# Routing four sequences at once with three row buffers, and the experts' first bias inside the first product

## Chip, core and metric

The kernel runs on one core of one Trainium2 chip. The core has five engines that work side by side: PE (TensorE, matmuls), DVE (VectorE), ACT (ScalarE), POOL (GpSimd, here above all the indirect DMAs) and SP (here the issuer of plain DMAs). They wait for each other by semaphores. The metric is the time of one execution on the device in microseconds (us), as the median of several runs.

## What is computed

A batch of 32 sequences of 256 tokens with 128 channels passes through one pre-norm layer: attention with a residual, then a mixture of experts with a residual.

```python
def attn(x):                       # after an outer layernorm without weights
    xn = layernorm(x) * ln_w + ln_b
    q, k, v = split(xn @ w_qkv)    # 8 heads of 8 channels
    q, k = l2norm(q), l2norm(k)
    a = softmax(causal(q @ k.T * 8.0))
    return (a @ v) @ w_out
def ffn(h):
    n = h * rsqrt(mean(h*h) + 1e-8) * norm_weight
    shared = relu(n @ sw1 + sb1) @ sw2 + sb2
    p = sigmoid(n @ router_w.T)                # 8 experts
    scores, idx = top_k(p, 2)
    w = scores / (sum(scores) + 1e-6)
    routed = sum_k w_k * (relu(n @ ew1[idx_k] + eb1[idx_k]) @ ew2[idx_k] + eb2[idx_k])
    return shared + routed
x = x + attn(layernorm(x))
x = x + ffn(layernorm(x))
```

The hidden width of each expert is 512. The kernel exploits that a token goes to two experts of eight: it sorts tokens by expert.

## The kernel before

**Rounds (to about 354 us).** A sequence is two tiles of 128 tokens. Each engine has a function `body` that does one round: for every step of the work it takes the sequence that is so many rounds old (`at(k)` gives sequence i - k). So five to seven sequences are under way at once, and the order of the lines in each `body` is the order in the engine's queue. The rounds 0 to 8 and the last seven are written out (`peeled`); between them runs a loop of two rounds per pass, in which semaphore waits and addresses come from registers. Steps of a sequence on DVE, in the order of rounds: `statistics_a`, `centre_a`, `qk_lengths`, `qk_normalise`, `qk_low`, `qk_evacuate` (the copy qkT, L944), `normalise_o`, `residual`, `statistics_f`, `centre_f` (zf), `z_low`, then the routing. `z` holds a sequence's normalised rows as two fp16 parts (high by ACT in `z_high`, low by DVE in `z_low`) plus two columns, token number and second expert. PE transposes `z` (`z_transposes`), ACT copies the result to `nT`, `route` makes the logits, ACT's `exp_logits` writes `el`.

**Routing.** `choose` (DVE, parts 1 to 8) makes the probabilities, the top two by `max` and `max_index`, the gates and `picks` (0 or 1 for each expert). PE's `ranks` (L529, L530) counts, by products with a triangle and a matrix of ones, how many tokens before this one went to the same expert; `picked` carries the sum of earlier tiles. `number` (DVE) turns this into a row number, and POOL's `send` writes each tile's rows twice by an indirect DMA into the buffer `sent_rows`. There are two `z` buffers, one sequence each. The bank of the rank products (`f_bank`) is also that of the x transposes and of `qkv`.

**Weights.** For each of nine experts (0 is the shared one) SP loads the raw weights (`load_raw`), ACT makes the fp16 high parts (`split_high`) and DVE the low parts (`split_low`); SP keeps them in DRAM. Three splits lie in the rounds 0 to 3, six in the shared expert's units.

**Shared expert (16 units) and expert slots (39).** A unit is 512 tokens. `up`: 12 products of 512 columns into four banks (three products stand for one of higher precision). ACT's `hidden` reads each bank twice, with relu and bias: to `hf` in fp32 (L793) and to `hT` high in fp16 (L794). DVE's `hidden_low` makes hT low = hf - hT high (L1128). `down`: 48 products of 128 columns. `output` (y, L1133) adds the second bias. PE does up(j), then down(j-1). Slots also load the rows (`load_rows`), transpose them and send the results by POOL. At the end, both results of a token are combined (`combine`).

Of the kernel before, what the change touches and what calls it, by code (L numbers as in the profile page):

```python
# [6 lines left out]
def preln_attention_moe(nc, x_in, ln_w, ln_b, w_qkv, w_out, norm_w, router_w,  # L7
# [16 lines left out]
    P = 128  # L24
# [23 lines left out]
    W1_ROW = HC * P + HC  # L48
    W2_ROW = HC * D + D
    SPARE_ROW = E * REGION  # L50
    SLOTS = TOPK * TOKENS // BLK + E - 1

    ctx = ExitStack()
    with ctx:
# [12 lines left out]
        expert_no = sb("expert_no", [P, E])  # L67
# [5 lines left out]
        nw_s = sb("nw_s", [P, 1])  # L73
# [36 lines left out]
        z = [sb(f"z{u}", [P, TPS, ROW]) for u in range(2)]  # L110
        nT = [sb(f"nT{u}", [P, 2, SEQ], fp16) for u in range(2)]

        el = [sb(f"el{u}", [P, TPS, E]) for u in range(2)]
        den, pr = sb("den", [P, TPS, E]), sb("pr", [P, TPS, E])
        top, topi = sb("top", [P, TPS, 8]), sb("topi", [P, TPS, 8], u32)
        topf = sb("topf", [P, TPS, TOPK])
        wsum, rw = sb("wsum", [P, TPS]), sb("rw", [P, TPS])
        chosen = [sb(f"chosen{u}", [P, TPS, TOPK, E]) for u in range(2)]
        picks = [sb(f"picks{u}", [P, TPS, E], fp16) for u in range(2)]
        picked = [sb(f"picked{u}", [P, TPS, E], fp16) for u in range(2)]  # L120
        rank, rank_k = sb("rank", [P, TPS, E]), sb("rank_k", [P, TPS, TOPK, E])
        row_f = sb("row_f", [P, TPS, TOPK])
        row_u = [sb(f"row_u{u}", [P, TPS, TOPK], u32) for u in range(2)]

        total16 = sb("total16", [P, E], fp16)
# [14 lines left out]
        hf = sb("hf", [P, HC, BLK])  # L140
# [21 lines left out]
        w_high_done, w_split_done = sems("w_high_done w_split_done")  # L162
# [8 lines left out]
        route_step, pick_step, picks_done, rank_psum, rank_read, rank_step, rows_done = sems("route_step pick_step picks_done rank_psum rank_read rank_step rows_done")  # L171
        rows_sent = [sem("rows_sent0"), sem("rows_sent1")]
        total_done, total_psum, table_step, table_done, filled = sems("total_done total_psum table_step table_done filled")
# [4 lines left out]
        ROUTE_STEPS, RANK_STEPS = 6, 2  # L178
# [15 lines left out]
        LAST_STEP = 7  # L194
        FIRST = LAST_STEP + 2 + LAST_STEP % 2
        ROUNDS = NSEQ + LAST_STEP

        EARLY = 3

        def rounds(eng, body, split=None, delay=0):  # L200

            def peeled(i):
                body(lambda k: [(i - k, (i - k) % 2)] if 0 <= i - k < NSEQ else [])
            for i in range(FIRST):
                peeled(i)
                if split is not None and 0 <= i - delay < EARLY:  # L210
                    split(i - delay)
            with eng.Fori(FIRST, NSEQ - 1, 2) as r:
                for v in range(2):
                    body(lambda k: [(r + (v - k), (v - k) % 2)])
            for i in range(NSEQ, ROUNDS):
                peeled(i)
# [55 lines left out]

        def row_parts(buf):

            return [buf[:, :, :].bitcast(fp16)[:, :, k * D:(k + 1) * D] for k in range(2)]

        CONSTS = 2
        SMALL = 16 * 6
# [4 lines left out]
        def _(sp):  # L283
            small = [(lnw_sb[:, :], ln_w.unsqueeze(1)), (lnb_sb[:, :], ln_b.unsqueeze(1)), (nw_sb[:, :], norm_w.unsqueeze(1)),
                     (wqkv_sb[:, :], w_qkv), (wout_sb[:, :], w_out), (rwT_sb[:, :], router_w)]
# [14 lines left out]
            def body(at):  # L300
# [12 lines left out]
            def load_raw(n):  # L313
# [6 lines left out]
                sp.dma_start(packed(n, u)[1][:, HC * D:], b2.partition_broadcast(P)).then_inc(raw_in[u], 16)  # L320

# [36 lines left out]
            def slot(i, u, w2=True, w1=True, rows=True):  # L358

                j = i + NB  # L360
                if w1:
                    e = expert_of(i + 2)
                    wait_apart(sp, h_done, (j + 1) * HC)
# [19 lines left out]
            for u in range(2):  # L383
                sp.wait_ge(rows_sent[u], 16 * TPS * TOPK * (NSEQ // 2))
# [36 lines left out]
        def _(pe):  # L421
# [81 lines left out]
            def z_transposes(s, u):  # L503
# [3 lines left out]
                for k, part in enumerate(row_parts(z[u])):  # L507
# [13 lines left out]
            def ranks(s, u):  # L521

                pe.wait_ge(picks_done, s + 1)
                through(pe, xnT_done, s + 4)
                if isinstance(s, int):
                    through(pe, qkn_done, s + 3)
                    through(pe, rank_read, s - 1)
                dst = f_bank[:, 0:TPS * E]
# [3 lines left out]
            def body(at):  # L532
# [37 lines left out]
            pe.wait_ge(total_done, 1)  # L570
            nc.tensor.matmul(bank[4][:, 0:E], ones16[:, :], total16[:, :], start=True, stop=True).then_inc(total_psum, 1)
# [74 lines left out]
        def _(act):  # L646
# [15 lines left out]
            def z_high(s, u):  # L662
                wait(act, rows_sent[u], in_turn(s, u, 16 * TPS * TOPK) - 16 * TPS * TOPK)
                wait(act, zT_psum, s - 1)
                act.wait_ge(z_done, s + 1)
                nc.scalar.copy(row_parts(z[u])[0], zf[:, :, :]).then_inc(z_high_done, 1)
# [584 lines left out]
```

## Time and profile before

| what | us |
|---|---|
| median of the runs | 727.76 (723.4 to 729.79, 3 runs) |
| the profiled execution's own time | 727.46 |
| its span, first to last instruction | 725.6 |
| rounds, to the first line of the slot table (L1103) | 0 to 353.7 |
| busy: PE, DVE, ACT, POOL | 584.3, 555.1, 543.0, 280.9 |

The mean granted clock of TensorE was 0.946. Busy shares are means over stages with different limits, so the stages have to be read apart. In the rows further down, a line gives the start, the duration, the engine, the line of the kernel, the operation with its output and inputs, and in brackets how long the engine was idle before and what ended that.

### The profile page before, as it was taken

To read this page: it belongs to the slowest core of one execution; us is meant where nothing else is said; L and a number is where in the kernel's file an instruction comes from. 1 tells how busy PE (TensorE), PEld (TensorE's weight loads), DVE (VectorE), ACT (ScalarE), POOL (GpSimd) and SP (SyncE) were. 2 spreads that over 40 slices of the span, in tenths; PEclk is the share of its full clock that TensorE was granted. 3 is DMA by queue.
4 is the path that set the end of the run, shared out by engine and by line. 5 is a ranking of instruction groups with operands and counts; after the bars stand their busy time and mean duration, and the time that the engine had idled before them with its cause. 6 is when DMAs were issued, how large, how long until landed. Compare 5 with 4: busy or idle time off the path is not lost.

```text
span 725.6 us, 22504 instructions
## 1 busy us (share of the span) xinstructions
PE 584.3 (81%) x6621; PEld 404.0 (56%) x6621; DVE 555.1 (77%) x2095; ACT 543.0 (75%) x1291; POOL 280.9 (39%) x317
## 2 busy tenths in 40 slices
PE   1798888888887888887599997999999999999000
PEld 0455555555555545554377775777777777777000
DVE  3578887888887888887788885888888878887276
ACT  3688777777886778785599995887888888886154
POOL 2013343334432443344400000566666666676300
PEclk9999999999999999999699999999999999999555
DMA  5101111111111111111662324576776677674598
GB/s 141 48 28 56 54 60 53 43 51 58 58 51 36 58 58 51 41 48 46 170 140 99 129 78 127 163 195 193 195 197 198 196 196 194 191 201 127 145 326 253
DMA packets 91345, 86.20 MB, mean 119 GB/s; under 512 B 9649, under 2 KB 72433, under 8 KB 91313
## 3 DMA queue, kind: packets, MB, share of 16 engines
q1 hardware_dynamic: 82224, 67.05, 33.7%
q0 software_dynamic: 9088, 18.76, 7.5%
q8 instruction: 15, 0.25, 0.1%
q14 instruction: 18, 0.14, 0.1%
HBM read 51.51 MB, written 30.07 MB: 112 GB/s over the span
## 4 chain that ended last, share of the span: by engine, by line
PE 51%; DVE 18%; issue 10%; ACT 9%; SPq 4%; DMA 4%; POOL 2%; DVEq 1%; ACTq 0%; POOLq 0%
PE bank L600 19%; PE bank L591 18%; PE bank L435 3%; ACT probs L653 3%; PE bank L479 3%; PE bank L448 3%; PE bank L581 2%; DVE qk L937 2%; SPq L400 2%; ACT nT L740 2%; DVE bn_f L883 2%; DVE topi L998 2%; DVE qkn L927 1%; DMA got<-out_rows 1%; PE bank L480 1%
## 5 line engine op out<-in xcount | busy, mean ns | idle before, releaser
L871 POOL DMA_INDIRECT out_rows<-y,dest x156 | 152.2, 976 | 168.7 <-DVE y L1133 129.6
L856 POOL DMA_INDIRECT sent_rows<-z,row_u x128 | 124.2, 970 | 229.3 <-DVE row_u L1034 199.7
L1128 DVE TENSOR_TENSOR hT<-hf,hT 128x512 f16<-128x512 f32 x220 | 150.8, 691 | 52.4 <-ACT hT L794 44.8
L793 ACT ACTIVATE hf<-bank,w_in 128x512 f32<-128x512 f32 x156 | 109.4, 701 | 44.4 <-PE bank L591 43.4
L653 ACT ACTIVATE probs<-bank 128x384 f32<-128x384 f32 x256 | 110.9, 489 | 1.3 <-PE bank L466 1.3
L600 PE MATMUL bank<-w_in,hT 128*128 128x128 f16 x1872 | 110.9, 219 | 1.0 <-issue 1.0
L591 PE MATMUL bank<-xsT,w_in 128*128 128x512 f16 x468 | 109.1, 383 | 1.1 <-DVE xsT L1144 1.1
L794 ACT ACTIVATE hT<-bank,w_in 128x512 f16<-128x512 f32 x156 | 110.0, 705 | 0.0
L600 PEld LDWEIGHTS bank<-w_in,hT 128*128 128x128 f16 x1872 | 106.2, 98 | 1.4 <-issue 1.2
L591 PEld LDWEIGHTS bank<-xsT,w_in 128*128 128x128 f16 x468 | 44.5, 99 | 48.6 <-issue 2.2
L479 PE MATMUL bank<-probs,vx 128*32 128x256 f32 x512 | 62.2, 399 | 0.0
L793 ACT ACTIVATE hf<-bank,sw_sb 128x512 f32<-128x512 f32 x64 | 46.7, 730 | 6.3 <-PE bank L591 5.5
L457 PE MATMUL bank<-mask_low,mask_scale 128*128 128x256 f16 x256 | 49.6, 275 | 2.1 <-DVE qkT L944 0.6
L794 ACT ACTIVATE hT<-bank,sw_sb 128x512 f16<-128x512 f32 x64 | 47.0, 734 | 0.0
L805 ACT ACTIVATE got<-got,gates 128x128 f32<-128x128 f32 x64 | 20.4, 389 | 35.0 <-DMA got<-out_rows 35.0
L600 PEld LDWEIGHTS bank<-sw_sb,hT 128*128 128x128 f16 x768 | 44.1, 98 | 3.7 <-DVE hT L1128 0.4
L529 PE MATMUL bank<-picks,before 128*128 128x16 f16 x32 | 5.9, 183 | 49.9 <-DVE picked L1016 49.9
L591 PE MATMUL bank<-nT_all,sw_sb 128*128 (+1 forms) x192 | 45.7, 389 | 0.1
L600 PE MATMUL bank<-sw_sb,hT 128*128 128x128 f16 x768 | 45.5, 219 | 0.0
L480 PE MATMUL bank<-probs,vx 128*32 128x128 f32 x512 | 40.1, 280 | 0.0
L464 PE MATMUL bank<-qkT 32*128 32x256 f16 x256 | 36.5, 278 | 0.0
L480 PEld LDWEIGHTS bank<-probs,vx 128*32 128x32 f32 x512 | 27.2, 113 | 15.2 <-issue 1.1
(150 smaller groups left out, 1092.8 us busy)
## 6 DMA issues: line engine op xcount, KB each, us to landing
w_in<-w_parts SPq DMA_DIRECT2D x39, 320.0 KB
xs<-sent_rows SPq DMA_DIRECT2D x39, 260.0 KB
w_in<-w_parts SPq DMA_DIRECT2D x39, 258.0 KB
got<-out_rows SPq DMA_DIRECT2D x32, 256.0 KB, 4.5
x_all<-in_L_attn_x_dram SPq DMA_DIRECT2D x32, 128.0 KB
nT_all<-nT SPq DMA_DIRECT2D x32, 128.0 KB
out_dram<-x_all SPq DMA_DIRECT2D x16, 256.0 KB, 4.3
w_parts<-w_in SPq DMA_DIRECT2D x8, 320.0 KB, 2.6
```

The lines of the kernel that those rows point to most:

```text
L457: nc.tensor.matmul(dst[:, 0:2 * P].rearrange("p (b n) -> p b n", b=2), mask_scale[:, :], mask_low[:, :].unsqueeze(1).broadcast_to((P, 2, P ...
L464: nc.tensor.matmul(dst[:, 0:3 * P].rearrange("p (b n) -> p b n", b=3)[:, 0:3:2, :], qkT[rows, 1, 0, g, :], qkT[rows, 0, :, g, :], start=Fa ...
L479: nc.tensor.matmul(dst, vx[u][:, 0, 2 * k + hh, :], p[:, 0:3:2, :], start=True, stop=False)
L480: mm = nc.tensor.matmul(dst[:, 1, :], vx[u][:, 1, 2 * k + hh, :], p[:, 1, :], start=False, stop=True)
L591: mm = nc.tensor.matmul(bank[c][:, :], high_low(w1, HC * P, w)[:, c * P:(c + 1) * P], rows[k], start=(m == 0), stop=(m == 2))
L600: mm = nc.tensor.matmul(bank[4 + u][:, t * D:(t + 1) * D], hT[u][:, k, c, t * P:(t + 1) * P], high_low(w2, HC * D, w)[:, c * D:(c + 1) * D ...
L653: ins = nc.scalar.activation(probs[k][:, hh, :], s_bank[k % 2][hh][:, 0:3 * P], ACT.Exp, scale=SIM / QKS ** 2)
L793: nc.scalar.activation(hf[:, c, :], bank[c][:, :], ACT.Relu, bias=bias)
L794: nc.scalar.activation(hT[u][:, 0, c, :], bank[c][:, :], ACT.Relu, bias=bias).then_inc(h_done, 1)
L856: nc.gpsimd.indirect_dma_start(out=sent_rows, out_offset=bass.IndirectOffsetOnAxis(ap=row_u[u][:, t, k:k + 1], axis=0), in_=z[u][:, t, :], ...
L871: nc.gpsimd.indirect_dma_start(out=out_rows, out_offset=bass.IndirectOffsetOnAxis(ap=dest[u][:, t:t + 1], axis=0), in_=y[u][:, t, :], in_o ...
L1128: nc.vector.tensor_tensor(hT[u][:, 1, c, :], hf[:, c, :], hT[u][:, 0, c, :], ALU.subtract).then_inc(h_low_done, 1)
```

## The change

*Routing by groups.* `choose`, `ranks`, `number` and `send` work on a group of four sequences (`GS = 4`, eight tiles, `GT`). Their parts run only in some rounds: `group(k)` yields a group where the round is k rounds past its first sequence. Parts 1 to 8 of `choose` run in round 4g + 9, parts 9 to 15 in 4g + 10, `ranks` in PE's round 4g + 10, `number` in DVE's round 4g + 12. `max` and `max_index` handle one tile only; they are replaced by a maximum over the 8 experts, a comparison, a product with a falling row (`from_last`) and a second maximum that picks the first of equals, and the same again for the second expert. `ranks` has nine products instead of two per sequence. There are three `z` buffers of a whole group. All rounds (41 instead of 39) are written out; the loop is gone.

*Bias inside the first product.* The last of the 128 normalised channels follows from the others, since they have mean zero. So the last column of zf becomes the constant 1 (`centre_f` writes 127 columns), the last row of the first weights becomes the bias, and the last weight row is subtracted from all others. For this SP loads that row, spread over 127 partitions, and the bias, 512 elements of four bytes, to one partition; ACT scales (`w_last`), DVE folds. `hidden` then has one pass per bank, and DVE takes the low part from PSUM.

```diff
-            with eng.Fori(FIRST, NSEQ - 1, 2) as r:
-                for v in range(2):
-                    body(lambda k: [(r + (v - k), (v - k) % 2)])
-            for i in range(NSEQ, ROUNDS):
-                peeled(i)
+            for i in range(ROUNDS):
+                in_round(i)
                 if split is not None and 0 <= i - delay < EARLY:
                     split(i - delay)
...
+                for lo, hi in ((0, 112), (112, D - 1)):
+                    sp.dma_start(w1_last[u][lo:hi, :, :], w1[D - 1, :, 1:H1].partition_broadcast(hi - lo)).then_inc(raw_in[u], 16)
+                sp.dma_start(w1_last[u][D - 1:D, :, :], w1[:, :, 0].rearrange("p c -> c p").unsqueeze(0)).then_inc(raw_in[u], 16)
...
-                through(pe, rank_read, s - 4)
+                wait(pe, rank_read, (s - RANK_ROUND + 1) // GS + 1)
...
+            def ranks(g, u):
+
+                pe.wait_ge(picks_done, g + 1)
+                wait(pe, carry_done, g)
+                through(pe, xnT_done, g * GS + RANK_ROUND - 1)
+                through(pe, qkn_done, g * GS + RANK_ROUND - 2)
+                wait(pe, rank_read, g)
+                dst = f_bank[:, 0:GT * E]
                 nc.tensor.matmul(dst, before[:, :], picks[u][:, :, :].rearrange("p t e -> p (t e)"), start=True, stop=False)
-                nc.tensor.matmul(dst, ones16[:, :], picked[u][:, :, :].rearrange("p t e -> p (t e)"), start=False, stop=True).then_inc(rank_psum, 1)
+                for t in range(GT - 1):
+                    later = GT - 1 - t
+                    nc.tensor.matmul(f_bank[:, (t + 1) * E:GT * E].rearrange("p (t e) -> p t e", e=E), ones16[:, :],
+                                     picks[u][:, t:t + 1, :].broadcast_to((P, later, E)), start=False, stop=False)
+                nc.tensor.matmul(dst.rearrange("p (t e) -> p t e", e=E), ones16[:, :], carry[u][:, :].unsqueeze(1).broadcast_to((P, GT, E)),
+                                 start=False, stop=True).then_inc(rank_psum, 1)
...
-                for s, u in at(5):
-                    ranks(s, u)
                 for s, u in at(3):
                     pv(s, u, 3)
                 for s, u in at(2):
                     qk_transposes(s)
+                for g, u in group(RANK_ROUND):
+                    ranks(g, u)
                 for s, u in at(1):
                     qkv(s)
...
-                    wait(pe, h_done, (j - 1) * HC + (c + 1))
+                    wait(pe, h_low_done, (j - 1) * HC + (c + 1))
...
-                wait(act, rows_sent[u], in_turn(s, u, 16 * TPS * TOPK) - 16 * TPS * TOPK)
-                wait(act, zT_psum, s - 1)
+                wait(act, rows_sent[s // GS % ZG], s // GS // ZG * 16 * GT * TOPK)
...
+                    nc.scalar.activation(w1_last[u][:, :, :], w1_last[u][:, :, :], ACT.Copy, scale=last_s[:, :]).then_inc(w_last_done, 1)
...
+                    act.wait_ge(w_folded, n + 1)
+                    nc.scalar.copy(high_low(w1, HC * P, 0).rearrange("p (c h) -> p c h", c=HC), w1_last[u][:, :, :]).then_inc(w_high_done, 1)
...
-                    nc.scalar.activation(hf[:, c, :], bank[c][:, :], ACT.Relu, bias=bias)
-                    nc.scalar.activation(hT[u][:, 0, c, :], bank[c][:, :], ACT.Relu, bias=bias).then_inc(h_done, 1)
+                    nc.scalar.activation(hT[u][:, 0, c, :], bank[c][:, :], ACT.Relu).then_inc(h_done, 1)
...
-                    nc.vector.tensor_tensor(hT[u][:, 1, c, :], hf[:, c, :], hT[u][:, 0, c, :], ALU.subtract).then_inc(h_low_done, 1)
+                    nc.vector.scalar_tensor_tensor(hT[u][:, 1, c, :], bank[c][:, :], 0.0, hT[u][:, 0, c, :], ALU.max, ALU.subtract).then_inc(h_low_done, 1)
```

Three places in the order of instructions. First DVE in the second half of a round in the loop, from the first choice of a sequence on. Before:

```order
L994 MAX top<-pr 128x8 x2
L184 REGISTER_ALU
L998 MAX_INDEX topi<-top,pr 128x8 x2
L999 SCALAR_TENSOR_TENSOR wsum<-top 128x2
L184 REGISTER_ALU
L1001 CAST topf<-topi 128x4
L1002 RECIPROCAL rw<-wsum 128x2
L184 REGISTER_ALU
L1004 TENSOR_TENSOR chosen<-expert_no,topf 128x32
```

Eleven more rows of routing and registers follow before the round ends. Now the same place in a round of the first choice (4g + 9):

```order
L1017 TENSOR_SCALAR den<-el 128x64
L895 BN_STATS bn_a<-x_all 128x6 x2
L1020 RECIPROCAL pr<-den 128x64
L901 BN_AGGR mv_a<-bn_a 128x2 x2
L1002 TENSOR_REDUCE top<-pr 128x8
L1004 TENSOR_TENSOR equal<-pr,top 128x64
L1006 TENSOR_TENSOR ordered<-equal,from_last 128x64
L1008 TENSOR_REDUCE place<-ordered 128x8
L969 TENSOR_TENSOR x_all<-x_all,bank 128x256
L1010 TENSOR_TENSOR chosen<-ordered,place 128x8x8
```

The sequence's own operations (bn_a, mv_a, x_all) stand in the same order; routing stands between them once in four rounds, with 64 elements, and the register rows are gone.

Second, DVE at the start of a round, around the numbers. Before, in the loop:

```order
L937 TENSOR_TENSOR qk<-qkn,qk 128x16x16
L937 TENSOR_TENSOR qk<-qkn,qk 128x32x8
L184 REGISTER_ALU
L1016 TENSOR_TENSOR picked<-picked,chosen 128x8
L912 REGISTER_ALU
L902 ISA
L902 TENSOR_SCALAR zf<-x_all,mv_f,rstd_f 128x128
L902 ISA
L902 TENSOR_SCALAR zf<-x_all,mv_f,rstd_f 128x128
L1022 TENSOR_TENSOR rank<-bank,region_row 128x16
L1026 TENSOR_TENSOR rank_k<-chosen,rank 128x32
L963 TENSOR_TENSOR z<-zf,z 128x2x128
```

Now, in round 4g + 12:

```order
L949 TENSOR_TENSOR qk<-qkn,qk 128x16x16
L949 TENSOR_TENSOR qk<-qkn,qk 128x32x8
L1050 TENSOR_TENSOR rank<-bank,region_row 128x64
L914 TENSOR_SCALAR zf<-x_all,mv_f,rstd_f 128x127 x2
L1054 TENSOR_TENSOR rank_k<-chosen,rank 128x128
L975 TENSOR_TENSOR z<-zf,z 128x2x128
L956 COPY qkT<-bank 128x1024
```

rank, which waits for PE's products, has moved ahead of zf.

Third, PE at the end of a round. Before:

```order
L529 MATMUL bank<-picks,before 128x16
L530 MATMUL bank<-picked,ones 128x16
L479 MATMUL bank<-probs,vx 32x2x128
L480 MATMUL bank<-probs,vx 32x128
L479 MATMUL bank<-probs,vx 32x2x128
L480 MATMUL bank<-probs,vx 32x128
L448 MATMUL bank<-ident,qk 128x128 x8
L435 MATMUL bank<-wqkv_sb,xnT 128x192 x2
```

Now, in PE's round 4g + 10:

```order
L457 MATMUL bank<-ident,qk 128x128 x8
L538 MATMUL bank<-picks,before 128x64
L541 MATMUL bank<-picks,ones 128x56
L541 MATMUL bank<-picks,ones 128x48
L541 MATMUL bank<-picks,ones 128x40
L541 MATMUL bank<-picks,ones 128x32
L541 MATMUL bank<-picks,ones 128x24
L541 MATMUL bank<-picks,ones 128x16
L541 MATMUL bank<-picks,ones 128x8
L543 MATMUL bank<-carry,ones 128x64
L444 MATMUL bank<-wqkv_sb,xnT 128x192 x2
```

The rank products have moved from ahead of the last products with the probabilities to behind the transposes of qk, directly ahead of qkv, which uses the same bank.

## Rows read from the trace of the kernel before

**Rows 1.** Timeline of PE in shared expert and slots; busy time by windows (PE, PEld, DVE, ACT, POOL)

```profile
395.03 2.75 PE L591 MATMUL bank<-nT_all,sw_sb 128*128 x12
...
405.57 2.75 PE L591 MATMUL bank<-nT_all,sw_sb 128*128 x12
...
523.97 2.75 PE L591 MATMUL bank<-xsT,w_in 128*128 128x512 f16 x12
...
655.46 2.75 PE L591 MATMUL bank<-xsT,w_in 128*128 128x512 f16 x12
...
396.00:432.00 36.00, 36.00 (x418) 26.56 (x416) 31.20 (x52) 35.84 (x62) 0.00 (x0) 1.00 0.28 98
```

**Rows 2.** Who waited for whom: total us, times, longest

```profile
PE bank L529 <- DVE picked L1016: 49.9, 31, 2.9
```

**Rows 3.** Chain that ended last, a round of the loop: start us, us, link

```profile
248.46 0.38 DVE topi L998 x4
...
251.96 0.18 PE bank L529
```

**Rows 4.** The copy qkT (L944) on DVE: summary of its line, then its timeline

```profile
L944 DVE COPY qkT<-bank x32: 683/692/693, 24.0 to 331.2; 128x1024 f16<-128x1024 f16 x32
...
32.91 0.69 DVE L944 COPY qkT<-bank 128x1024 f16<-128x1024 f16 x1 [2.50 <-PE bank L448]
41.29 0.68 DVE L944 COPY qkT<-bank 128x1024 f16<-128x1024 f16 x1
...
69.30 0.69 DVE L944 COPY qkT<-bank 128x1024 f16<-128x1024 f16 x1
78.78 0.69 DVE L944 COPY qkT<-bank 128x1024 f16<-128x1024 f16 x1 [0.22 <-PE bank L448]
...
273.81 0.69 DVE L944 COPY qkT<-bank 128x1024 f16<-128x1024 f16 x1 [0.32 <-PE bank L448]
...
293.99 0.69 DVE L944 COPY qkT<-bank 128x1024 f16<-128x1024 f16 x1 [0.32 <-PE bank L448]
```

**Rows 5.** Timeline of the round without routing, DVE and PE

```profile
38.05 0.42 DVE L957 TENSOR_TENSOR x_all<-x_all,bank 128x256 f32<-128x256 f32 x1 [1.05 <-PE bank L500]
...
39.88 0.60 DVE L902 TENSOR_SCALAR zf<-x_all,mv_f,rstd_f 128x128 f32<-128x128 f32 x2
40.02 0.61 PE L448 MATMUL bank<-ident,qk 128*128 128x128 f16 x8 [0.26 <-issue]
```

**Rows 6.** Groups by shape, DVE: busy us, mean ns, idle before

```profile
L1128 DVE TENSOR_TENSOR hT<-hf,hT 128x512 f16<-128x512 f32 x220 | 150.8, 691 | 52.4 <-ACT hT L794 44.8 <-issue 6.9
...
L1133 DVE SCALAR_TENSOR_TENSOR y<-bank,w_in 128x512 f32<-128x512 f32 x39 | 27.0, 692 | 0.4
...
L991 DVE RECIPROCAL pr<-den 128x16 f32<-128x16 f32 x32 | 7.7, 240 | 0.2
...
L1013 DVE TENSOR_TENSOR picks<-chosen 128x16 f16<-128x16 f32 x32 | 5.4, 169 | 0.0
...
L1002 DVE RECIPROCAL rw<-wsum 128x2 f32<-128x2 f32 x32 | 5.1, 159 | 0.0
```

**Rows 7.** Timeline of POOL, a second send of a sequence

```profile
257.29 0.97 POOL L856 DMA_INDIRECT sent_rows<-z,row_u  x1 [0.31 <-issue]
```

**Rows 8.** Timeline of DVE at the end of the rounds

```profile
349.63 0.18 DVE L985 TENSOR_SCALAR den<-el 128x16 f32<-128x16 f32 x1 [1.67 <-ACT el L744]
...
353.73 0.17 DVE L1103 TENSOR_TENSOR fill_row<-bank,region_row 128x8 int32<-128x8 f32 x1 [0.28 <-PE bank L571]
```

**Rows 9.** Timeline of ACT at the start

```profile
10.41 0.72 ACT L677 ACTIVATE sw_sb<-w_raw,nw_s 128x512 f16<-128x512 f32 x1 [8.35 <-DMA sw_sb<-in_L_ffn_sb_dram]
```

**Rows 10.** DMA queues: packets, MB, share of 16 engines

```profile
q1 hardware_dynamic: 82224, 67.05, 33.7%
```

**Rows 11.** Timeline of SP's queue and of ACT in the shared expert

```profile
401.95 0.43 SPq L320 DMA_DIRECT2D w_in<-in_L_ffn_eb_dram  x1
...
411.08 0.77 ACT L677 ACTIVATE w_in<-w_raw,nw_s 128x512 f16<-128x512 f32 x1
```

More of the change, by code:

```diff
@@ L47, in preln_attention_moe @@
     ROW = D + 2
-    W1_ROW = HC * P + HC
+    W1_ROW = HC * P
     W2_ROW = HC * D + D
@@ L109, in preln_attention_moe @@
         zf = sb("zf", [P, TPS, D])
-        z = [sb(f"z{u}", [P, TPS, ROW]) for u in range(2)]
+        z = [sb(f"z{v}", [P, GT, ROW]) for v in range(ZG)]
         nT = [sb(f"nT{u}", [P, 2, SEQ], fp16) for u in range(2)]
[L113 to L125, printed above, removed]
+        el = [sb(f"el{u}", [P, GT, E]) for u in range(2)]
+        den, pr, pr_left = (sb(n, [P, GT, E]) for n in ("den", "pr", "pr_left"))
+        top, place = sb("top", [P, GT, TOPK]), sb("place", [P, GT, TOPK])
+        equal, ordered = sb("equal", [P, TOPK, GT, E]), sb("ordered", [P, TOPK, GT, E])
+        wsum, rw = sb("wsum", [P, GT]), sb("rw", [P, GT])
+        chosen = [sb(f"chosen{u}", [P, GT, TOPK, E]) for u in range(2)]
+        picks = [sb(f"picks{u}", [P, GT, E], fp16) for u in range(2)]
+        carry = [sb(f"carry{u}", [P, E], fp16) for u in range(2)]
+        group_sum = sb("group_sum", [P, E])
+        rank, rank_k = sb("rank", [P, GT, E]), sb("rank_k", [P, GT, TOPK, E])
+        row_f = sb("row_f", [P, GT, TOPK])
+        row_u = [sb(f"row_u{u}", [P, GT, TOPK], u32) for u in range(2)]
         fill_row = sb("fill_row", [P, E], i32)
@@ L506, in z_transposes @@
                 dst = b_bank[:, :].bitcast(fp16)
-                for k, part in enumerate(row_parts(z[u])):
+                for k, part in enumerate(row_parts(group_rows(z, s))):
                     for t in range(TPS):
@@ L568, in _ @@
             rounds(pe, body)
-            pe.wait_ge(total_done, 1)
-            nc.tensor.matmul(bank[4][:, 0:E], ones16[:, :], total16[:, :], start=True, stop=True).then_inc(total_psum, 1)
+            pe.wait_ge(rank_read, GROUPS)
+            pe.wait_ge(carry_done, GROUPS)
+            nc.tensor.matmul(bank[4][:, 0:E], ones16[:, :], carry[GROUPS % 2][:, :], start=True, stop=True).then_inc(total_psum, 1)
             def row_transposes(i, u):
@@ new lines, in choose @@
+                if part == 8:
+                    dve.wait_ge(route_step, steps + 7)
+                    nc.vector.scalar_tensor_tensor(pr_left[:, :, :], chosen[u][:, :, 0, :], -2.0, pr[:, :, :], ALU.mult, ALU.add).then_inc(route_step, 1)
+                if 9 <= part <= 13:
+                    first_of_equals(g, u, 1, part - 9)
+                if part == 11:
+                    nc.vector.scalar_tensor_tensor(wsum[:, :], top[:, :, 0], W_EPS, top[:, :, 1], ALU.add, ALU.add).then_inc(el_read, 1)
@@ new lines, in choose @@
+                if part == 15:
+                    dve.wait_ge(picks_done, g + 1)
+                    nc.vector.reduce_sum(group_sum[:, :], picks[u][:, :, :].rearrange("p t e -> p e t"), AX.X).then_inc(carry_step, 1)
+                    dve.wait_ge(route_step, steps + 14)
+                    nc.vector.tensor_tensor(gates[:, g * GT:(g + 1) * GT, :], top[:, :, :], rw[:, :].unsqueeze(2).broadcast_to((P, GT, TOPK)), ALU.mult)
+                    dve.wait_ge(carry_step, g + 1)
+                    wait(dve, rank_psum, g)
+                    nc.vector.tensor_tensor(carry[1 - u][:, :], carry[u][:, :], group_sum[:, :], ALU.add).then_inc(carry_done, 1)
@@ L1041, in body @@
                 for s, u in at(6):
                     centre_f(s)
-                for s, u in at(7):
-                    number(s, u, 1)
-                    number(s, u, 2)
+                for g, u in group(RANK_ROUND + 2):
+                    number(g, u, 2)
+                for g, u in group(CHOOSE_ROUND + 1):
+                    choose(g, u, 9)
                 for s, u in at(6):
                     z_low(s, u)
+                for g, u in group(CHOOSE_ROUND + 1):
+                    choose(g, u, 10)
@@ L1048, in body @@
                 for s, u in at(4):
                     qk_evacuate(s)
+                for g, u in group(RANK_ROUND + 2):
+                    number(g, u, 3)
                 for s, u in at(2):
                     centre_a(s)
-                for s, u in at(7):
-                    number(s, u, 3)
-                    number(s, u, 4)
+                for g, u in group(RANK_ROUND + 2):
+                    number(g, u, 4)
+                for g, u in group(CHOOSE_ROUND + 1):
+                    choose(g, u, 11)
```

255 lines of the change are left out of this document (137 added, 118 removed).

## The prediction

> **What bounds the kernel now.** I read the page first, then the waits, then the chain of waits inside one round, then the timeline of DVE. The program has four stages: rounds of attention and routing (to about 354 us), the shared expert, the expert slots (to about 671 us) and the combination.
>
> In the shared expert two units take 405.57 - 395.03 = 10.54 us, and a slot 5.72: (655.46 - 523.97)/23 [rows 1]. A unit on PE is 12 products of 512 columns and 48 of 128 columns, a slot has 8 transposes more, and the timeline shows them end to end: PE bounds both stages. ACT and DVE have idle time in them. What the second half of the change takes off ACT there (the four hf operations of a unit) is off the path.
>
> The rounds are different. PE stands still before the rank products, 49.9 us in 31 times [rows 2], and the chain that ended last passes through the routing on DVE (topi is a link) to that product [rows 3]. The heartbeat of a round is the copy qkT: 32 of them from 24.0 to 331.2 us, so 307.2 us for 31 intervals. In the loop two rounds take 293.99 - 273.81 = 20.18 us, 10.09 each. The 21 intervals from 78.78 to 293.99 take 215.2, and 21 x 10.09 is 211.9: the remaining 3.3 us belong to a few longer rounds, and I keep them. One interval holds a whole round of attention and no routing: 32.91 to 41.29, 8.38 us [rows 4]. So routing each sequence, with the loop's register work, costs 1.71 us per round on the path. That is the prize.
>
> **The change, part by part.**
>
> *Routing by groups.* The routing operations of a sequence leave three rounds of four. Their places in the chain close up and the round falls to 8.38 us; the nT copy and the route products are missing from that interval, but in the next round they fit without moving the exp behind them. The loop of two rounds becomes written-out code, so waits are against constants; that gain is inside the same 8.38, which comes from a written-out round. Floor: 31 x 8.38 = 259.8 us.
>
> What a group adds back, in its four rounds:
> - Round c (first choice). Before the residual DVE idles 1.05 us [rows 5]. Into this go den, pr and four dependent steps. An operation of 16 elements takes 169 ns, and with 64 I take 0.22 to 0.24; each dependent one starts about when the one before it ends. A reciprocal goes from 159 ns at 2 elements to 240 at 16 [rows 6], 5.8 ns each, so 0.52 us at 64. They fill the gap and pass it by about 0.4; pr_left adds 0.05. I take 0.45.
> - Round c+1: equal sits between z_low and the copy qkT, 0.13 to 0.15; the others fall into the waits for z, rsum and qkn and into the same 1.05 us. I take 0.15. Seven such pairs of rounds lie in the 31 intervals: 7 x 0.6 = 4.2 us.
> - Round c+3 is the new wait. PE now makes the rank products after the transposes of qk, and DVE waits for them ahead of centre_f, where before it ran centre_f at once. The transposes start at 40.02 and take 0.61 [rows 5]. Nine products of at most 64 columns cost at most what these eight of 128 columns do; I take 0.5. Release 0.15, rank 0.24 less overlap: centre_f (zf) starts near 41.4 instead of 39.88, 1.5 us late. Queued behind it on DVE are z_low and qkT, and PE waits for both before the next scores; qkv waits for rank_read too, but only 1.2 us, beside it. Bounds: nothing (if the round has other slack) and 2.0. Six lie in the 31 intervals: 9.0 us.
>
> With the same 3.3 us for longer rounds and 0.5 for the first interval, which PE's start sets (8.9 before): 259.8 + 4.2 + 9.0 + 3.3 + 0.5 = 276.8 instead of 307.2, a gain of 30.4 us.
>
> POOL sends 16 rows of a group in one burst. A send follows the one before by 1.27 us [rows 7], so a burst takes 20.3 us of the about 36 us of four rounds. The third buffer of rows gives five rounds between the numbers of a group and the first write of its successor in that buffer: nothing waits.
>
> *The tail.* From the last el to the first line of the table the path was 353.73 - 349.63 = 4.1 us [rows 8]. Now den, pr and the chain of 12 further steps to picks take 0.24 + 0.52 + 12 x 0.25 = 3.8, products with release 0.9, rank and the three steps of the numbers, which DVE runs ahead of the table, 1.2: 5.9 us, +1.8. The last rounds have less routing in them, -1.0. Sum +0.8, and I would not be surprised by 0 or 3.
>
> *The start.* ACT begins with the first weights at 10.41 us, when their last load has landed; it stood idle 8.35 us for it [rows 9]. Now two small loads stand ahead and three follow it: five issues of about 0.46 us, 2.3. The last moves 512 elements of four bytes, and no row has such packets; q1 spent 33.7% of 16 x 725.6 us on 82,224 packets, 47.6 ns each [rows 10]. Spread over 16 engines that is 1.5 us, over four 6.1, on one 24.4. Each split moreover becomes two ping-pongs of ACT and DVE and one 512-element pass more: about 0.9 us, three times. The start thus costs from 2.3 + 1.5 less what was idle anyway, about 4, to 12; I take 7, near four engines with part of it hidden.
>
> The page DMA: Bandwidth & Descriptors of the Trainium skill (section on why a DMA increments its semaphore by 16) says that the number of engines is the largest number up to 16 that divides the slowest dimension on both sides, and that is 4 here. With it the load takes the 6.1 us, with a full spread 1.5, and the sum would be 3 us lower. No row of before has a load of this kind.
>
> *The shared expert and the slots.* hT's low part is now max(bank, 0) - high straight from PSUM. The old one takes 691 ns, and the same form from PSUM (y) 692 [rows 6]: no difference. PE gives the bank back only after DVE's pass, one pass later than after ACT's, but ACT saves a pass before it, and a chunk is wanted again 5.3 us later. During the splits DVE is busy 31.20 of 36 us [rows 1], 9.1 of the 10.54 of two units; the fold adds 0.7 net of the bias copy, 9.8: it still fits, narrowly. If it did not, each microsecond too much would cost one per split, six times. The raw loads of an expert follow the one before at 401.95 (its last issue), and ACT takes them at 411.08 [rows 11]. Three more issues leave 7.8 us; at four engines the last needs about 2.3 + 6.1 = 8.4, late by 0.6 at most, which the idle time of ACT hides. I take 0 for both stages, bounds -0.6 (ACT's shorter last unit) and +6. The combination is untouched.
>
> **Sum.** Span: 725.6 - 30.4 + 0.8 + 7 - 0.6 = 702.4. The profiled execution took 1.9 us more than its span (727.46), so 704.3; its time is 0.3 below the median of the runs, 727.76. I say 704.5.
>
> **Rivals.**
> 1. *Less is won.* A written-out round with routing per sequence took 78.78 - 69.30 = 9.48 us [rows 4]. If the bursts and the wait for the ranks use the room up, a mean of 9.4 gives 291 for the intervals, 15.8 won, and 719. For it: three operations on ACT and DVE are close to each other everywhere. Against: 8.38 is measured. Chance 0.14.
> 2. *More is won.* The wait in c+3 costs nothing because the chain through ACT ends later, and the start costs only 4: 692. For it: DVE's idle spots; against: the 1.5 us are a plain sequence of dependent steps. Chance 0.13.
> 3. *Slower: the four-byte loads come late.* One per expert, six of them inside the shared expert, where ACT's queue holds the hidden operations behind the wait. With lateness L per expert the cost is 6L and the start grows too. On four engines it decides at 69 ns a packet (L = 3.3, 23 us gone); at 47.6 it does not. If one engine carries all 512, the last lands 24.4 + 2.3 us after its issue, 19 late: 6 x 19 = 114, and 18 more at the start, near 835. For it: the packets' price and spread are in no row. Against: two known prices have to be off. Chance 0.08.
>
> The rest, 0.65, is the forecast.
>
> **How the numbers follow.** Range: downwards rival 2, 692. Upwards the start at 12 (+5), late loads (+6), the group's costs doubled (+4) and rival 1's 719: 722. About 0.12 lies above, 0.06 below. A measurement of this kernel tells about 1% from no change, so the limits are 720.5 and 735. Faster by over 1%: the forecast, rival 2 and somewhat over half of rival 1, 0.86. Within 1%: 0.06. Slower: rival 3, 0.08.
>
> **What would show it.** Heartbeat of qkT: about 8.4 us in rounds without a group's work, 8.8 in c, 8.5 in c+1, near 9.9 in c+3, with DVE idle before rank and PE's idle time before the rank products gone. First qkT near 31 us. Units and slots unchanged at 5.27 and 5.72, ACT half as busy there. It is wrong if the plain rounds do not come near 8.4 (another chain binds), or if ACT waits for raw loads between 330 and 420 us.

## The result and the profile after

| | before | after |
|---|---|---|
| median of the runs, us | 726.06 (723.4 to 729.79, 4 runs) | 697.35 (696.24 to 698.38, 4 runs) |
| profiled span, us | 725.6 | 696.6 |
| first copy qkT | 23.98 | 29.94 |
| 31 intervals of qkT | 307.2 | 271.1 |
| last qkT to the first shared product | 22.4 | 23.0 |
| from there to the end | 372.0 | 372.6 |

The ratio is 0.959, 95% interval 0.9561 to 0.9619: 4.1% faster. Of the 29.0 us of span the rounds gave 36.1, the start took 6.0 back, and the two stretches behind the rounds 0.6 each.

The timeline of DVE after, the line of the copy qkT (start, duration; in brackets the idle time before and what ended it). It answers to [rows 4]:

```profile
29.94 0.69 DVE L956 COPY qkT<-bank 128x1024 f16<-128x1024 f16 x1 [1.20 <-PE bank L457]
37.92 0.69 DVE L956 COPY qkT<-bank 128x1024 f16<-128x1024 f16 x1 [1.47 <-PE bank L457]
...
63.22 0.68 DVE L956 COPY qkT<-bank 128x1024 f16<-128x1024 f16 x1
71.69 0.68 DVE L956 COPY qkT<-bank 128x1024 f16<-128x1024 f16 x1
80.37 0.68 DVE L956 COPY qkT<-bank 128x1024 f16<-128x1024 f16 x1
88.83 0.68 DVE L956 COPY qkT<-bank 128x1024 f16<-128x1024 f16 x1
98.36 0.68 DVE L956 COPY qkT<-bank 128x1024 f16<-128x1024 f16 x1
...
301.01 0.68 DVE L956 COPY qkT<-bank 128x1024 f16<-128x1024 f16 x1
```

Read the differences: 8.47 is a plain round, 8.68 the round with the first choices of a group, 8.46 plain or with the second choices, 9.53 the round with the rank. This pattern of four comes six times within the 31 intervals (later 8.52, 8.75 to 8.93, 8.52 to 8.61, 9.59); the last three are 8.79, 8.65 and 8.31.

Who waited for whom, after (total us, times, longest), beside [rows 2]:

```profile
DVE rank L1050 <- PE bank L543: 6.5, 7, 1.0
PE bank L538 <- DVE picks L1032: 4.2, 1, 4.2
ACT w_last L691 <- DMA w_last<-in_L_ffn_sw_dram: 12.0, 1, 12.0
```

PE's 49.9 us before the rank products are down to 4.2, all of it in the tail; in their place DVE waits 0.98 us for the rank six times within the intervals, and 0.60 us once behind them. ACT waits for raw weights once, at the start, and nowhere in the shared expert. The round with the rank, DVE and PE:

```profile
96.81 0.22 DVE L1050 TENSOR_TENSOR rank<-bank,region_row 128x64 f32<-128x64 f32 x1 [0.98 <-PE bank L543]
96.95 0.59 DVE L914 TENSOR_SCALAR zf<-x_all,mv_f,rstd_f 128x127 f32<-128x127 f32 x2
```

```profile
95.93 0.61 PE L457 MATMUL bank<-ident,qk 128*128 128x128 f16 x8
96.38 0.19 PE L538 MATMUL bank<-picks,before 128*128 128x64 f16 x1
96.40 0.32 PE L541 MATMUL bank<-picks,ones 128*128 128x56 f16 x7
96.58 0.19 PE L543 MATMUL bank<-carry,ones 128*128 128x64 f16 x1
97.18 0.89 PE L444 MATMUL bank<-wqkv_sb,xnT 128*128 128x192 f32 x4 [0.41 <-DVE rank L1050]
```

The shared expert: the timeline of PE and the busy time by windows (PE, PEld, DVE, ACT, POOL, then granted clock, DMA share, GB/s), beside [rows 1]; the second window lies in the slots:

```profile
371.47 2.75 PE L606 MATMUL bank<-nT_all,sw_sb 128*128 x12
376.74 2.75 PE L606 MATMUL bank<-nT_all,sw_sb 128*128 x12
382.01 2.75 PE L606 MATMUL bank<-nT_all,sw_sb 128*128 x12
```

```profile
367.00:403.00 36.00, 36.00 (x417) 26.50 (x415) 32.05 (x52) 21.61 (x37) 0.00 (x0) 1.00 0.37 113
416.00:642.00 226.00, 225.65 (x2687) 170.01 (x2685) 179.44 (x426) 92.53 (x155) 144.00 (x149) 0.99 0.64 182
```

Two units still take 10.54 us. ACT went from 35.84 of 36 us to 21.61, and nothing became faster for it, because PE has no gap.

Between the last rounds and the shared expert both kernels run at the lower level of TensorE's clock: the mean granted clock is 0.51 from 343 to 357 us before and 0.50 from 310 to 327 us after (1.2 GHz), in stretches in which PE is busy less than half of the time.

### The profile page after: what moved, and what is told of

It is laid out like the page before. It is cut to its first block, busy times and chain, and to the rows that moved or that the text cites. A ratio compares the mean times of both kernels' runs of the same rounds, so it can differ in the third digit from the quotient of the medians.

```text
span 696.6 us, 20355 instructions
## 1 busy us (share of the span) xinstructions
PE 577.0 (83%) x6629; PEld 397.1 (57%) x6629; DVE 510.6 (73%) x1565; ACT 416.3 (60%) x1080; POOL 281.0 (40%) x315
## 4 chain that ended last, share of the span: by engine, by line
PE 57%; DVE 13%; ACT 11%; issue 7%; SPq 6%; DMA 3%; POOL 2%; ACTq 0%; POOLq 0%; DVEq 0%
PE bank L615 19%; PE bank L606 19%; PE bank L466 4%; ACT probs L668 4%; DVE zf L914 3%; PE bank L473 3%; PE bank L596 2%; SPq L409 2%; DVE qkT L956 2%; PE bank L496 2%; POOL out_rows L883 2%; PE bank L488 2%; ACT z L680 2%; ACT qk L706 1%; DMA got<-out_rows 1%
## 5 line engine op out<-in xcount | busy, mean ns | idle before, releaser
L808 ACT ACTIVATE hT<-bank 128x512 f16<-128x512 f32 x220 | 131.3, 597 | 176.6 <-PE bank L606 168.7
L871 POOL DMA_INDIRECT sent_rows<-z,row_u x128 | 125.8, 983 | 220.6 <-DVE row_u L1063 183.7
L1182 DVE SCALAR_TENSOR_TENSOR hT<-bank,hT 128x512 f16<-128x512 f32 x220 | 141.6, 685 | 19.1 <-ACT hT L808 19.1
L488 PE MATMUL bank<-probs,vx 128*32 128x256 f32 x512 | 56.1, 389 | 0.0
L1198 DVE COPY xsT<-bank 128x1024 f16<-128x1024 f16 x39 | 26.9, 691 | 17.5 <-PE bank L596 17.5
L489 PE MATMUL bank<-probs,vx 128*32 128x128 f32 x512 | 38.5, 273 | 0.0
L1257 DVE SCALAR_TENSOR_TENSOR x_all<-got,gates,x_all 128x128 f32 (+1 forms) x64 | 18.2, 348 | 19.8 <-DMA got<-out_rows 19.8
L1187 DVE SCALAR_TENSOR_TENSOR y<-bank,w_in 128x512 f32<-128x512 f32 x39 | 26.9, 691 | 7.1 <-PE bank L615 5.0
L969 DVE TENSOR_TENSOR x_all<-x_all,bank 128x256 f32<-128x256 f32 x32 | 13.4, 419 | 25.5 <-PE bank L509 25.5
```

Of the source, the lines that this page charges most:

```text
L488: nc.tensor.matmul(dst, vx[u][:, 0, 2 * k + hh, :], p[:, 0:3:2, :], start=True, stop=False)
L489: mm = nc.tensor.matmul(dst[:, 1, :], vx[u][:, 1, 2 * k + hh, :], p[:, 1, :], start=False, stop=True)
L808: nc.scalar.activation(hT[u][:, 0, c, :], bank[c][:, :], ACT.Relu).then_inc(h_done, 1)
L871: nc.gpsimd.indirect_dma_start(out=sent_rows, out_offset=bass.IndirectOffsetOnAxis(ap=row_u[u][:, t, k:k + 1], axis=0), in_=z[g % ZG][:, t ...
L1182: nc.vector.scalar_tensor_tensor(hT[u][:, 1, c, :], bank[c][:, :], 0.0, hT[u][:, 0, c, :], ALU.max, ALU.subtract).then_inc(h_low_done, 1)
L1187: nc.vector.scalar_tensor_tensor(y[u][:, :, :], bank[4 + u][:, :].rearrange("p (t d) -> p t d", t=BT), WS ** -2, w2[:, HC * D:W2_ROW].unsq ...
```

## The experiments

**Theory.** The rounds were bound by the routing of each sequence and by the loop; the second half of the change only costs, at the start; the new price per group is DVE's wait for the rank. **Rivals.** The loop costs nothing and all is due to grouping; the relieved ACT pays for itself; the four-byte loads make the start long; qkv's bank, not DVE's wait, makes the rank round long.

| run | median | ratio, 95% interval | first qkT | 31 intervals |
|---|---|---|---|---|
| rounds written out only (e1) | 707.82 | 0.9746 (0.9705 to 0.9787) | 24.02 | 287.0 |
| groups only (e2) | 691.97 | 0.9527 (0.9481 to 0.9573) | 24.34 | 270.9 |
| bias half only (e3) | 729.76 | 1.0035 (1.0011 to 1.006) | 29.11 | 305.3 |
| contiguous row (e4) | 697.14 | 0.9592 (0.9547 to 0.9637) | 28.90 | 272.0 |
| ranks early (e5) | 693.24 | 0.9543 (0.9509 to 0.9577) | 29.43 | 268.6 |
| rank read late (e6) | 692.50 | 0.9534 (0.9492 to 0.9576) | 30.68 | 266.4 |
| groups, both moves (e7) | 686.15 | 0.9433 (0.9399 to 0.9467) | 24.19 | 264.7 |
| e7, splits later (e8) | 686.17 | 0.9456 (0.9415 to 0.9497) | 20.30 | 267.4 |
| two row buffers (e9) | 761.25 | 1.047 (1.0439 to 1.0501) | 30.15 | 336.3 |
| e7, groups of two (e10) | 686.81 | 0.9457 (0.9428 to 0.9487) | 23.58 | 264.7 |

Each ratio is against runs of the kernel before on the same chip.

**e1: the loop.**

```diff
-            for i in range(FIRST):
+            for i in range(ROUNDS):
                 peeled(i)
                 ...
-            with eng.Fori(FIRST, NSEQ - 1, 2) as r:
-                for v in range(2):
-                    body(lambda k: [(r + (v - k), (v - k) % 2)])
-            for i in range(NSEQ, ROUNDS):
-                peeled(i)
```

> The kernel before, with the rounds written out for every engine instead of a loop of two rounds; routing stays per sequence. Theory A (the loop and its waits against registers cost time on the path): a written-out round with routing took 9.48 us (78.78 - 69.30 in the trace of before), a looped one 10.09, so some 22 looped rounds give 13 to 14 us; if the longer rounds (3.3 us) go too, 17. Time 709 to 712 (ratio 0.976 to 0.981). Theory B (the rounds are bound by the routing chain alone, and the loop costs nothing): within 2 us of before. What stays to the changed kernel's 271.1 us for its 31 intervals is then due to the grouping.

Measured 707.82. A routed round is 9.31 or 9.32 us now, by its timeline of DVE:

```profile
97.22 0.69 DVE L939 COPY qkT<-bank 128x1024 f16<-128x1024 f16 x1
106.53 0.69 DVE L939 COPY qkT<-bank 128x1024 f16<-128x1024 f16 x1
```

The intervals lost 20.2 of the 36.1 us: 21 looped ones went from 10.09 to 9.32 (16 us), and the longer rounds (3.3) are gone. So more than half of what the rounds gained came with the loop's removal alone, and theory B falls. The routing chain still binds what is left, as the waits between 24 and 311 us say:

```profile
PE bank L524 <- DVE picked L1011: 28.6, 29, 1.0
```

The windows from 24 to 301 us, of before, e1 and after, in this order:

```profile
24.00:301.00 277.00, 232.04 (x2576) 148.19 (x2575) 221.38 (x1192) 214.79 (x658) 96.67 (x100) 0.98 0.15 49
```

```profile
24.00:301.00 277.00, 244.83 (x2770) 155.97 (x2772) 231.77 (x1287) 226.78 (x709) 104.60 (x108) 1.00 0.17 53
```

```profile
24.00:301.00 277.00, 251.08 (x2880) 158.04 (x2880) 205.19 (x842) 238.58 (x739) 94.46 (x96) 1.00 0.17 53
```

Before, one of the two longest rounds (109.14 to 120.45, 11.31 us) lay on a fall of the granted clock:

```profile
109.00:114.00 5.00, 4.96 (x52) 3.04 (x51) 3.99 (x20) 4.46 (x15) 1.93 (x2) 1.00 0.21 66
114.00:120.00 6.00, 4.03 (x46) 2.53 (x45) 4.32 (x26) 3.73 (x12) 1.93 (x2) 0.84 0.10 33
120.00:125.00 5.00, 4.86 (x46) 3.29 (x45) 3.36 (x14) 3.29 (x12) 1.86 (x2) 0.85 0.14 42
```

Within these windows it stood at 0.50, for some 3.5 us from 118 on, just behind a wait of PE for the routing (1.97 us, to 117.77). Eight other waits of 1.95 to 1.99 us in the loop were followed by no fall. e3, which keeps the loop, has two such rounds again (11.23 and 11.19 us), each with a fall behind such a wait. The two written-out kernels have a mean of 1.00 over this window. What the clock decides by, no run here tells.

**e2 and e3: the halves.** e2 keeps `up`, `hidden`, `load_raw` and both splits as before and takes all of the routing; e3 the reverse. The core of what e3 has and e2 lacks:

```diff
+                for lo, hi in ((0, 112), (112, D - 1)):
+                    sp.dma_start(w1_last[u][lo:hi, :, :], w1[D - 1, :, 1:H1].partition_broadcast(hi - lo))...
+                sp.dma_start(w1_last[u][D - 1:D, :, :], w1[:, :, 0]...)
-                    nc.scalar.activation(hf[:, c, :], bank[c][:, :], ACT.Relu, bias=bias)
```

> The changed kernel without the second half: routing by four sequences, but the bias of the first product as before (hf, four ACT operations more in each unit, no differences of weight rows, no extra loads). Theory A (the second half only costs, at the start): the first qkT back at about 24.0 us instead of 29.9, the 31 intervals near 271, shared expert and slots unchanged: 691 to 692, ratio 0.951. Theory B (the relieved ACT also helps in the slots or rounds, and pays for the start): 697 or more. ACT should be as busy in shared expert and slots as in the kernel before.

> The kernel before with only the second half of the change (bias inside the first product, differences of weight rows, their loads and splits). Theory A: the start is 6 us later (first qkT near 30 instead of 23.98) and nothing else moves: 732, ratio 1.008. Theory B (relieving ACT gains in the shared expert and the slots): at or under 726. Theory C (four-byte loads late inside the shared expert): 6 times the lateness on top, visible as ACT idle before the first pass of a split.

Measured 691.97 and 729.76. The groups alone have the whole gain in the intervals (270.9, the changed kernel 271.1); the second half costs 5.6 us at the start beside e2, 5.1 beside before. In e2's windows ACT is full again in the shared expert and doubled in the slots, and the stages are as long as after:

```profile
353.00:403.00 50.00, 48.80 (x565) 35.89 (x562) 42.21 (x70) 48.28 (x83) 0.00 (x0) 1.00 0.35 117
410.00:635.00 225.00, 223.98 (x2669) 168.73 (x2668) 181.61 (x423) 183.22 (x310) 147.07 (x148) 0.99 0.66 183
```

Theory A holds in e2. In e3 the time rose by 2.5 us (0.8 to 4.4 by the interval) where 6 were expected: in its profile 1.9 came back in the intervals (most looped rounds are 9.78 and 10.29 in turn, before 9.89 and 10.30) and 1.8 behind them. The changed kernel has no loop, and there this is not given back. Which operation shortened the looped rounds stays open.

**e4: the four-byte load.** The bias is left out of the first products; a contiguous weight row stands in its place.

```diff
-                sp.dma_start(w1_last[u][D - 1:D, :, :], w1[:, :, 0].rearrange("p c -> c p").unsqueeze(0))...
+                sp.dma_start(w1_last[u][D - 1:D, :, :], w1[D - 1:D, :, 1:H1])...
```

> The changed kernel, but the third new load of every expert reads one contiguous weight row in place of the bias (512 elements of four bytes, each apart in memory): same size, same place in the queue, same issues. The bias is left out of the first product, so the output differs. Theory A (prediction: four-byte packets over a few engines, 6.1 us against 1.5): the first pass of ACT starts 3 to 5 us earlier than 14.05 and the time falls by 3 or more, to 694. Theory B (the loads that stand before it, two of 65 KB and the broadcasts, land last; the four-byte load is hidden among them): the first pass of ACT moves by less than 1 us and the time by less than 1.

Measured 697.14, the first shared product at 324.0 us as after. ACT's first pass, after and in e4:

```profile
14.05 0.72 ACT L691 ACTIVATE w_last<-w_last,last_s 128x512 f32<-128x512 f32 x1 [11.98 <-DMA w_last<-in_L_ffn_sw_dram]
```

```profile
13.23 0.72 ACT L691 ACTIVATE w_last<-w_last,last_s 128x512 f32<-128x512 f32 x1 [11.15 <-DMA w_last<-in_L_ffn_sw_dram]
```

0.82 us, of which nothing reaches the end of the rounds: theory B in its size, but not in its reason, since the four-byte load was not hidden among the others. The contiguous load lands about as long after its issue (13.23 - 8.58 = 4.65) as the last load did before (10.41 - 5.83 = 4.58), and this load is all that differs, so the four-byte load was the last to land, at least 0.8 us behind a contiguous row in its place. It also held the queue up: SP's next issue took 2.25 us (at 8.69), in e4 0.44 (at 8.62), which no later stage felt.

**e5 and e6: the rank.** e5 moves `ranks` ahead of `qk_transposes` in PE's `body`, e6 moves `number(g, u, 1)` behind `centre_f` in DVE's.

```diff
+                for g, u in group(RANK_ROUND):
+                    ranks(g, u)
                 for s, u in at(2):
                     qk_transposes(s)
-                for g, u in group(RANK_ROUND):
-                    ranks(g, u)
```

> The changed kernel with PE's rank products of a group put ahead of the transposes of qk instead of behind them, nothing else. Theory A (the excess of round c+3, 1.07 us over a plain one, is DVE's wait for these products): they need only picks, long there, so they run while PE waits for DVE's low part of qk; DVE's idle time before rank (6.5 us in 7 times) falls under 1 us, round c+3 falls from 9.53 to about 8.7, the time by 5 to 6 us from 697.35, to 692 (ratio 0.952). Theory B (c+3 is long because qkv waits for rank to free its bank): rank is read earlier too, but the order of PE stays, and the round falls by under 0.3 us; the time by 2 at most.

> The changed kernel with DVE reading the rank after centre_f instead of before it; PE's order as in the changed kernel. Theory A (what is queued behind DVE's wait matters, above all centre_f): centre_f no longer waits, and takes 0.59 us out of the wait; c+3 falls to about 8.9 to 9.1, the time by 3 to 4 us, to about 694. Theory B (qkv's bank matters): rank comes later, qkv with it, c+3 stays at 9.5 or grows, the time is 697 or more.

Measured 693.24 and 692.50. Rank and centre_f, in e5 and then in e6:

```profile
96.58 0.22 DVE L1050 TENSOR_TENSOR rank<-bank,region_row 128x64 f32<-128x64 f32 x1 [0.42 <-PE bank L543]
96.73 0.59 DVE L914 TENSOR_SCALAR zf<-x_all,mv_f,rstd_f 128x127 f32<-128x127 f32 x2
```

```profile
96.65 0.60 DVE L914 TENSOR_SCALAR zf<-x_all,mv_f,rstd_f 128x127 f32<-128x127 f32 x2
97.58 0.23 DVE L1050 TENSOR_TENSOR rank<-bank,region_row 128x64 f32<-128x64 f32 x1 [0.33 <-PE bank L543]
```

In e5 the rank round fell from 9.53 to 8.97, and the wait stayed at 0.42, since PE begins the products only at 96.14, behind the last products with the probabilities. In e6 it fell to 8.79, though rank and qkv come as late in the round as in the changed kernel: 7.98 and 8.35 us behind the copy qkT in both (this copy starts at 88.83 after and at 89.60 in e6; all of e6 lies 0.7 us later from the first qkT on). So what is queued behind DVE's wait sets the length, and qkv's bank does not. My sizes were off by some 1 us each (too high for e5, too low for e6).

**e7 and e8: the best version.**

> Only the routing by groups (bias as in the kernel before), with both moves: rank products ahead of the transposes of qk, and rank read after centre_f. Expected from the sum of the parts: 691.97 - 6 = 686 (ratio 0.944); by theory B of the two runs before 690 or more.

> As the run before, and the first three weight splits one round later on ACT and on DVE. In the group-only kernel ACT stands idle 8.7 us for the raw weights at 10.79, while the statistics of the first sequence are there at 7.3; x could go on 3.5 to 4.5 us earlier. Theory A (the weights hold the first sequence up at the start): first qkT near 20 to 21 instead of 24.3, and the time 3 us lower than the run before, 683. Theory B (what the splits give up at the start they take in the fuller rounds that follow, or the next sequences' loads are not there): first qkT earlier, but the same gain back within the first four intervals, time 686.

e7 measured 686.15: 1.6% below the changed kernel and 5.7% below the kernel before. Its rank rounds are plain ones (100.07 - 91.60 = 8.47):

```profile
90.18 0.60 DVE L908 TENSOR_SCALAR zf<-x_all,mv_f,rstd_f 128x128 f32<-128x128 f32 x2
90.70 0.22 DVE L1042 TENSOR_TENSOR rank<-bank,region_row 128x64 f32<-128x64 f32 x1
91.60 0.68 DVE L950 COPY qkT<-bank 128x1024 f16<-128x1024 f16 x1
...
100.07 0.68 DVE L950 COPY qkT<-bank 128x1024 f16<-128x1024 f16 x1
```

e8 delays `split_high` on ACT and `split_low` on DVE by a round each. The first qkT comes 3.9 us earlier, the first interval is 10.8 instead of 8.0 us long, and the median is the same: theory B. On DVE a split now stands ahead of the low part of the second sequence's qk.

**e9: the third buffer.**

```diff
-    ZG = 3
+    ZG = 2
```

> The changed kernel with two row buffers instead of three. In the changed kernel the 16 sends of the first group run from 100.75 to 121.55 us, and the first write of the third group's rows stands at 114.58. Theory A (the third buffer is what lets the bursts lie beside the rounds): with two buffers ACT waits for the last send and its landing, about 7 to 9 us, and this for each of the six groups from the third on, since the stall shifts the next burst as much: 40 to 54 us more, 737 to 751, slower than the kernel before. Theory B (the rounds have slack that takes the wait up): under 15 us more, 712 at most.

Measured 761.25, above both theories' ranges. ACT's first write of the third group's rows, and its waits between 24 and 380 us:

```profile
123.58 0.40 ACT L680 CAST z<-zf 128x256 f16<-128x256 f32 x1 [8.65 <-DMA sent_rows<-z,row_u]
```

```profile
ACT z L680 <- DMA sent_rows<-z,row_u: 49.8, 6, 8.7
```

The six waits are 49.8 us, as theory A had it; against the same rounds of the changed kernel the rounds that hold them are longer by 45.4 us in all. The rounds right behind them are longer by another 18.9, and there the windows around the first wait show the clock:

```profile
113.90:125.00 11.10, 2.79 (x32) 1.84 (x26) 2.77 (x12) 2.38 (x9) 6.48 (x7) 0.76 0.13 44
125.00:135.00 10.00, 9.87 (x77) 5.31 (x76) 6.03 (x32) 6.58 (x21) 0.00 (x0) 0.50 0.09 28
135.00:146.00 11.00, 10.16 (x117) 7.23 (x113) 6.53 (x25) 8.05 (x26) 0.00 (x0) 0.92 0.09 26
```

PE stood still for 8.08 us, then worked at 0.50 of its clock, the 1.2 GHz level, for 10 us, nearly without a gap (9.87 us busy). Intervals went 16.66, 11.63, 10.15, 8.51, where the changed kernel has 8.68, 8.47, 9.54, 8.46: 8.0 us for the wait, and 3.8 in the two rounds behind it. The fall to 0.50 stands in each of the six stalls. That the 18.9 us are the clock's is read from these windows; no run separates it.

**e10: the size of the group.** e7 with `GS = 2`.

> As e7 (groups, no fold, rank products ahead of the transposes, rank read after centre_f), but with groups of two sequences instead of four: operations of 32 elements instead of 64, twice as often. Theory A (only the rounds with a group's choice cost, by the operations in the gap before the residual): in e7 a group's first choice costs 0.2 to 0.4 us over a plain round; twice as many of them, each a little cheaper because reciprocals and reductions have half the elements, 1 to 3 us more than e7's 686.15: 687 to 689. Theory B (a group's steps have a fixed price on the path wherever they stand, so that price per sequence falls with the group): a round of e1 (groups of one, 9.32 us) lies 0.75 above e7's mean of 8.54, groups of two would lie about 0.25 to 0.35 above it, 8 to 11 us more: 694 to 697.

Measured 686.81, e7 is inside its range of runs (682.96 to 688.30), and the intervals sum to the same 264.7 us: rounds with a first choice now take 8.62 or 8.63 between plain ones of 8.52, 0.1 where the larger group had 0.2 or more. Theory B, a fixed price per group on the path, falls: between four and two the size of the group does not matter. Groups of one with these steps in these places were not run, so how much of the 16.1 us between e1's intervals and e2's (287.0 and 270.9) is batching, and how much the new steps and their places in the queues, stays open.

## Why the prediction was right

697.35 against 704.5 forecast, inside 692 to 722, between the forecast and the rival "more is won". The mechanism held: the rounds fell to the length of the one without routing, the rank wait was the new price, the start grew, and the stages behind kept their length to 0.6 us. Of the sizes some were off in opposite directions: in the intervals plain rounds were put 3.4 us too low and the other terms 9.2 too high, so that the sum came within 5.7 is in part luck. Step by step:

- **Plain round 8.38, floor 259.8.** It is 8.46 early and 8.52 late, mean about 8.49: 3.4 us too low for 31.
- **c and c+1, 0.45 and 0.15.** Measured 0.1 to 0.4, and about 0: 1.8 us in all instead of 4.2. The gap before the residual took the larger operations; the reciprocal of 64 elements took 0.55 (0.52 taken).
- **c+3, 1.5.** The wait came where it was put, 0.98 us with rank and centre_f behind it, and cost 1.07; six of them, as counted: 6.4 us instead of 9.0. e5 to e7 show that this wait was the whole excess (e7's intervals sum to 6.3 us less than e2's). The transposes start 7.10 us behind the copy qkT, as in the rows it was worked out from (7.11). The products began 0.45 us behind them instead of 0.61 and took about 0.4 us instead of 0.5, the release 0.04 instead of 0.15.
- **Longer rounds, 3.3 kept.** The step that failed: they belonged to the loop and the granted clock (e1), not to the work. One round of 8.79 near the end is 0.3 of them. **First interval, 0.5 long:** it was 0.5 short, and the last one 0.2. Together 259.8 + 3.4 + 1.8 + 6.4 + 0.3 - 0.5 - 0.2 = 271.0, measured 271.1, forecast 276.8.
- **1.71 us "for routing, with the loop's register work".** The sum was right, the halves stayed unnamed: 0.77 is the loop, about 0.85 the routing (9.32 - 8.47), and 0.09 the plain round that was taken too short.
- **The tail, +0.8.** From the last qkT to the first shared product it was +0.6, to the first line of the table (324.58) +1.0. Den and pr start at 319.07, and 12 steps at 0.26 us end with picks at 322.76. From the last el to the table it is 5.5 us (5.9 forecast, 4.1 before), so the last rounds saved 0.4 and not 1.0. Part of both tails lies at a granted clock of 0.50, and no run here tells what that costs.
- **The start, +7.** +6.0. The issues and the splits were right: ACT's first pass follows the last issue, which ends at 8.65 instead of 5.83 (2.8, forecast 2.3), and from that pass to qkT it takes 15.89 instead of e2's 13.55 (2.3, forecast 2.7). The four-byte load was mis-sized: it put ACT's start off by 0.8 us against a contiguous row, where four engines at 47.6 ns a packet would give 6.1 and even a full spread 1.5; the 7 held about 2.0 for it. The Trainium skill's rule that I had weighed (page DMA: Bandwidth & Descriptors, section on why a DMA increments its semaphore by 16), four engines for this load, is thus not borne out together with 47.6 ns a packet; whether the load is spread further or its packets are cheaper, no run here tells.
- **Shared expert and slots, 0.** 10.54 us per two units as before; from the first shared product to the end +0.6 (forecast -0.6). e2, which lacks the second half, takes 372.9 us there (690.6 - 317.71), so the 0.6 is not its price. DVE's 32.05 of 36 us are 9.4 of the 10.54 of two units, where 9.8 was forecast. PE waited for DVE's hT once, 1.06 us ahead of the second unit's products (329.31), and nowhere else for a bank. Rival 3, late loads, had no ground.
- **The third buffer, nothing waits.** True, and e9 shows the price: 64 us without it.
- **The median.** It lies 1.0 us under the profiled execution's 698.38, where the forecast put it 0.2 above: 1.2 of the 7.2 us between 704.5 and 697.35 come from that.

## What to carry over

When an operation is batched over several units, look for the one step of the batch that another engine waits for, and what is queued behind that wait; here one step moved in each of two queues was worth 5.8 us (691.97 to 686.15), while halving the batch from four to two cost nothing. Try the written-out loop by itself before crediting the redesign: it was more than half of what the rounds gained. Taking work off an engine that nothing waits for pays nothing and costs its setup; the second half of this change is better left out.

## What was not expected of the hardware

- A stall cost more than its length: behind 8.65 us of waiting on ACT, 8.08 on PE, PE ran 10 us at 0.50 of its clock (1.2 GHz), and 3.8 us more were lost in two rounds. The six waits of 49.8 us made the kernel 64 us slower.
- In the looped kernel the granted clock fell in two of the looped rounds (mean 0.84 over 6 us, 0.50 for some 3.5 of them), behind waits of PE of 1.97 and 1.96 us; eight as long had no fall behind them. In the written-out ones it was 1.00 over 277 us. All fall to 0.50 ahead of the shared expert.
- Here a loop of two rounds on five engines cost 0.77 us a round against the same code written out.
- 512 elements of four bytes, apart in memory, landed at least 0.8 us later than a contiguous row of the same size, and the next issue in the queue took 2.25 us instead of 0.44.
